# A vision tower's two expert rounds put in one block, with the weight split moved into the mixing stage

**Trace summary.** The page is one execution under the profiler, slowest core; times in us unless marked ns, Lnnn a source line. Parts: engine busy times, 40 slices in busy tenths (PEclk is TensorE's granted clock), DMA queues, the critical chain, the costliest instruction groups (busy, mean ns, idle before and its releaser), DMA issues. The chain is left out here.

```text
span 1305.6 us, 24949 instructions
## 1 busy us (share of the span) xinstructions
PE 984.0 (75%) x8476; PEld 708.6 (54%) x8477; DVE 803.3 (62%) x2064; ACT 561.4 (43%) x1032; POOL 520.9 (40%) x377
## 2 busy tenths in 40 slices
PE   6879997777899988988340599999703369999970
PEld 6855554445578766787340366666503336666640
DVE  6845688885586878444579544444368854444436
ACT  4459885754644565543377133333201123332320
POOL 5830438156644344311268244444206023443420
PEclk9989998988889989999655699999955579999995
DMA  6313421303010000100275011111151011111116
GB/s 226 107 29 95 116 66 23 106 22 86 11 32 6 8 11 22 22 2 1 85 212 162 29 56 56 55 55 56 43 141 50 24 33 53 56 56 56 56 54 200
DMA packets 72115, 84.12 MB, mean 64 GB/s; under 512 B 47840, under 2 KB 52640, under 8 KB 71520
## 3 DMA queue, kind: packets, MB, share of 16 engines
q1 hardware_dynamic: 58016, 43.68, 12.1%
q0 software_dynamic: 8256, 22.56, 5.7%
q10 hardware_dynamic: 5760, 16.78, 4.4%
HBM read 56.45 MB, written 26.53 MB: 64 GB/s over the span
## 5 line engine op out<-in xcount | busy, mean ns | idle before, releaser
L1213 POOL DMA_INDIRECT y_d<-e_ys,e_target x86 | 84.9, 987 | 235.3 <-DVE e_ys L1538 235.3
L1398 ACT ACTIVATE e_gt_h<-ps 128x512 f16<-128x512 f32 x86 | 51.3, 597 | 227.9 <-PE ps L1301 227.9
L1291 PE MATMUL ps<-experts_hi,e_xt_h 128*128 x344 | 132.4, 385 | 0.7 <-ACT e_xt_h L1389 0.5
L1291 PE MATMUL ps<-experts_hi,e_xt_l 128*128 x344 | 132.3, 385 | 0.0
L1291 PE MATMUL ps<-experts_lo,e_xt_h 128*128 x344 | 132.2, 384 | 0.0
L1526 DVE SCALAR_TENSOR_TENSOR e_raw<-ps,e_raw 128x512 f32<-128x512 f32 x86 | 59.5, 692 | 110.1 <-PE ps L1291 110.1
L1204 POOL DMA_INDIRECT e_raw<-zn_d,e_token x86 | 84.2, 979 | 83.5 <-DVE e_target L1505 58.0
L1530 DVE TENSOR_TENSOR e_gt_l<-ps,e_gt_h 128x512 f16<-128x512 f32 x86 | 59.5, 692 | 66.6 <-ACT e_gt_h L1398 66.6
L1311 PE MATMUL ps<-experts_hi,e_gt_h 128*128 x344 | 93.8, 273 | 3.1 <-DVE e_gt_l L1530 3.1
L1311 PE MATMUL ps<-experts_hi,e_gt_l 128*128 x344 | 93.8, 273 | 0.0
L1311 PE MATMUL ps<-experts_lo,e_gt_h 128*128 x344 | 93.8, 273 | 0.0
(11 more groups left out here) (247 smaller groups left out, 3091.4 us busy)
## 6 DMA issues: line engine op xcount, KB each, us to landing
e_raw<-experts_dram ACTq DMA_DIRECT2D x24, 512.0 KB, 3.9
e_wide<-y_d SPq DMA_DIRECT2D x16, 576.0 KB, 4.7
t_xin<-x_dram SPq DMA_DIRECT2D x8, 864.0 KB, 4.6
gram_d<-g_gsb SPq DMA_DIRECT2D x128, 40.5 KB
g_gram<-gram_d SPq DMA_DIRECT2D x4, 1296.0 KB, 5.9
zn_d<-e_wide SPq DMA_DIRECT2D x16, 288.0 KB, 2.7
g_w_out<-rest_dram ACTq DMA_DIRECT2D x16, 256.0 KB, 2.7
w_d<-g_w_out SPq DMA_DIRECT2D x4, 648.0 KB, 3.0
```

What stands on the lines that cost most here:

```text
L1213: nc.gpsimd.indirect_dma_start(m.y_d, bass.IndirectOffsetOnAxis(ap=target[:, q:q + 1], axis=0), ys[q % 2][:], None).then_inc(scattered[q % ...
L1291: last = nc.tensor.matmul(m.ps[:, 2 * p + c, :], x, w[:, bass.ds(e * (KD * FE) + k * FE, FE)], start=(n == 0), stop=(n == 3 * KD - 1))
L1398: nc.scalar.activation(gt_h[:], m.ps[:, GT, :], ACT.Copy).then_inc(gt_hi, 1)
```

**Old kernel.**

| what | value |
|---|---|
| median of 3 runs | 1305.64 us |
| profiled execution, its own time | 1307.31 us |
| profiled execution, span of the trace | 1305.6 us |
| mean granted TensorE clock | 0.869 of full speed |
| PE busy | 984.0 us (75%) |
| DVE busy | 803.3 us (62%) |
| ACT busy | 561.4 us (43%) |
| POOL busy | 520.9 us (40%) |
| DMA moved | 84.12 MB, mean 64 GB/s |
| expert weights, a piece of 512 KB | 24 issues, 3.9 us from issue to landing |
| reading back, a unit of 576 KB | 16 issues, 4.7 us from issue to landing |

**Reference program.**

```python
h = tok(x)
h = h + attn(layernorm(h))
z = layernorm(h)
for _ in range(2):
    z_norm = z * rsqrt(mean(z * z) + 1e-6) * norm_w
    scores = softmax(z_norm @ router_w)              # 8 experts
    vals, idx = top_k(scores, 2)
    vals = vals / (sum(vals) + 1e-9)
    cw = sum(one_hot(idx) * vals)                    # weight of each expert for each token
    mixed = sum_e cw[:, e] * ((silu(z_norm @ w1[e]) * (z_norm @ w3[e])) @ w2[e])
    z = z + mixed
out = h + z
```

**Patch.** Both rounds are written in one block. What it does, by parts:

- The next round's logits are made unit by unit behind the combination of the round before: combine a unit, transpose its rows of z (not the scaled ones), logits in float32 with norm_w multiplied into the router weights, choice of experts for that unit. The scaling by the root comes later, for the softmax and for the rows that are gathered, and ACT does it. norm_w is multiplied into w1 and w3.
- The first round takes its mean squares from the variance of the last norm. The second round's squares are all made by ACT.
- Expert weights are split in units 4 to 7 of the mixing stage: ACT makes the high half, DVE the low half, both are stored to DRAM, and the expert block loads them in 8 DMAs.
- Reading back has 4 buffers for 2; the output is stored from ACT's queue; POOL's addition of the base runs inside the second loop, one unit for each slot.
- In mixing, PSUM banks of the inner matmuls are turned by two, the last units' down projections are divided, and the last batch of solving is ended a unit earlier.

```diff
+        E_UNITS = {4: (0, 3, 7), 5: (7, 10, 14), 6: (14, 17, 21), 7: (21, 24, 24)}
+            def expert_hi(t):                       # ACT, ahead of heads(u + 1)
+                act.wait_ge(e_loaded[t % 3], 16 * (t // 3 + 1))
+                if t >= 3:
+                    act.wait_ge(e_stored[t % 3], 32 * (t // 3))
+                if t < 2 * E:
+                    for k in range(KD):
+                        half = slice(None), slice(k * FE, k * FE + FE)
+                        last = nc.scalar.activation(e_high[t % 3][half], e_raw[t % 3][half], ACT.Copy, scale=m.norm_ws[:, k:k + 1])
+                else:
+                    last = nc.scalar.activation(e_high[t % 3], e_raw[t % 3], ACT.Copy, scale=WS)
+                last.then_inc(e_hi, 1)
+            def expert_lo(t):                       # DVE, around residual(u) and second_norm(u)
+                dve.wait_ge(e_hi, ONE + t + 1)
...
+                    last = nc.vector.scalar_tensor_tensor(e_low[t % 3], e_raw[t % 3], WS, e_high[t % 3], ALU.mult, ALU.subtract)
+                last.then_inc(e_lo, 1)
+            def expert_out(t):                      # SP
+                sp.wait_ge(e_lo, ONE + t + 1)
+                sp.dma_start(m.ehi_d[:, t, :], e_high[t % 3]).then_inc(e_stored[t % 3], 16)
+                sp.dma_start(m.elo_d[:, t, :], e_low[t % 3]).then_inc(e_stored[t % 3], 16)
...
-            if first_round:
-                for t in range(PIECES):
-                    pool.wait_ge(w_split, 2 * t + 2 + stood(w_split))
-                    nc.gpsimd.tensor_tensor(m.experts_lo[:, t, :], raw[:, t % 3, :], m.experts_hi[:, t, :], ALU.subtract).then_inc(w_lo, 1)
+            n = PIECES // PARTS
+            for c in range(PARTS):
+                for dst, src in ((m.experts_hi, m.ehi_d), (m.experts_lo, m.elo_d)):
+                    act.dma_start(dst[:, c * n:(c + 1) * n, :], src[:, c * n:(c + 1) * n, :]).then_inc(w_loaded, 16)
...
+            def turn_over(r, u, b):
+                if r >= 1:
+                    pe.wait_ge(used, u + 1 + since(r - 1)(used))
+                        last = nc.tensor.transpose(m.ps[:, 2 * b + k, j * TT:(j + 1) * TT], m.n1[:, u, j * D + k * 128:j * D + (k + 1) * 128],
+            def logits(r, u, b):
+                for j in range(TPU):
+                    for k in range(KD):
+                        last = nc.tensor.matmul(log_ps[u % 4][:, j * E:(j + 1) * E], zt[b][:, k, j * TT:(j + 1) * TT],
+                                                m.router_w[:, k * E:(k + 1) * E], start=(k == 0), stop=(k == KD - 1))
...
+            for r in range(LOOPS):                  # DVE
+                if r == 0:
+                    first_squares()
+                    for u in range(UNITS):
+                        ins = best(r, u)
+                else:
+                    combine(r - 1, 0)
+                    for u in range(1, UNITS):
+                        combine(r - 1, u)
+                        best(r, u - 1)
+                    later_squares(r)
+                    ins = best(r, UNITS - 1)
+                chain.link(ins)
+                route(r)
+                loop(r)
```

More of the change, by code:

```diff
@@ L555, in feed_down @@
                 pe.wait_ge(a_lo, ONE + u * FC + FC)
-                for j in range(TPU):
+                for j in range(j0, j1):
                     terms = [x for f in range(FC) for x in passes(
@@ L561, in feed_down, with feed_down_last @@
                         last = nc.tensor.matmul(fed_ps[:, j * D:(j + 1) * D], a, b, start=(i == 0), stop=(i == len(terms) - 1))
+                if j1 == TPU:
+                    last.then_inc(y_ready, 1)
+            def feed_down_last(u):
+                pe.wait_ge(y_taken, ONE + u)
+                for f0, f1 in ((0, EARLY), (EARLY, FC)):
+                    pe.wait_ge(a_hi, ONE + u * FC + f1)
+                    pe.wait_ge(a_lo, ONE + u * FC + f1)
+                    for j in range(TPU):
+                        for f in range(f0, f1):
+                            for i, (a, b) in enumerate(passes(at_h[:, f, j * TT:(j + 1) * TT], at_l[:, f, j * TT:(j + 1) * TT],
+                                                              m.w2_hi[:, f * D:(f + 1) * D], m.w2_lo[:, f * D:(f + 1) * D])):
+                                last = nc.tensor.matmul(fed_ps[:, j * D:(j + 1) * D], a, b, start=(j != 1 and f == 0 and i == 0),
+                                                        stop=(j != 0 and f == FC - 1 and i == 2))
                 last.then_inc(y_ready, 1)
@@ L704, in _ @@
                 act.wait_ge(stored[p], UNITS * 128)
+            def expert_hi(t):
[9 more added lines that the diff above has]
+                last.then_inc(e_hi, 1)
             for u in range(UNITS):
+                if u in E_UNITS:
+                    for t in range(E_UNITS[u][0], E_UNITS[u][2]):
+                        expert_hi(t)
                 if u + 1 < UNITS:
@@ L985, in _ @@
                         at_b, at_k = solve(at_b, at_k, SLOT_US)
+            def expert_lo(t):
+                dve.wait_ge(e_hi, ONE + t + 1)
+                if t < 2 * E:
+                    for k in range(KD):
+                        half = slice(None), slice(k * FE, k * FE + FE)
+                        last = nc.vector.scalar_tensor_tensor(e_low[t % 3][half], e_raw[t % 3][half], m.norm_ws[:, k:k + 1], e_high[t % 3][half],
+                                                              ALU.mult, ALU.subtract)
+                else:
+                    last = nc.vector.scalar_tensor_tensor(e_low[t % 3], e_raw[t % 3], WS, e_high[t % 3], ALU.mult, ALU.subtract)
+                last.then_inc(e_lo, 1)
             LATE = BATCHES - 1
@@ L994, in _ @@
                 late = at_b == LATE and u >= 2
+                if u in E_UNITS:
+                    for t in range(E_UNITS[u][0], E_UNITS[u][1]):
+                        expert_lo(t)
                 residual(u)
@@ L998, in _ @@
                 second_norm(u)
-                if late:
-                    at_b, at_k = solve(at_b, at_k, 2.5)
+                if u in E_UNITS:
+                    for t in range(E_UNITS[u][1], E_UNITS[u][2]):
+                        expert_lo(t)
                 if 1 <= u < UNITS - 1:
                     heads(u + 1)
+                if u + 2 >= UNITS:
+                    rows_over(u)
                 if u >= 1:
                     rows_done(u - 1)
-                rows_over(u)
+                if u + 2 < UNITS:
+                    rows_over(u)
                 if u >= 1:
@@ L1147, in phase_moe @@
         assert 4 * D + 4 * FE <= 3 * PIECE
+        BACKS = 4
+        yb = [w.rearrange("p (j c d) -> p j c d", c=2, d=D) for w in
+              [wide[0][:], wide[1][:]] + [cut(i * TPU * 2 * D, TPU * 2 * D)[0:TT] for i in range(2)]]
         gt_h, gt_l = sb("gt_h", [128, FE], F16), sb("gt_l", [128, FE], F16)
@@ L1152, in phase_moe @@
         XT, GT, Y = 4, 5, 6
-        log_ps, pre_ps, cnt_ps = m.ps[0:TT, 4, 0:TILES * E], m.ps[0:TT, 5, 0:E * TILES], m.ps[0:TT, 6, 0:E * TILES]
+        log_ps = [m.ps[0:TT, 4 + b, 0:TPU * E] for b in range(4)]
+        pre_ps, cnt_ps = m.ps[0:TT, 5, 0:E * TILES], m.ps[0:TT, 6, 0:E * TILES]
         who_ps = m.ps[:, 7, 0:Q]
@@ L1163, in _ @@
         def _(sp):
[L1164 to L1175, removed]
@@ L1182, in _ @@
         @block.gpsimd
         def _(pool):
[L1184 to L1190, removed]
-            if first_round:
-                for t in range(PIECES):
-                    pool.wait_ge(w_split, 2 * t + 2 + stood(w_split))
-                    nc.gpsimd.tensor_tensor(m.experts_lo[:, t, :], raw[:, t % 3, :], m.experts_hi[:, t, :], ALU.subtract).then_inc(w_lo, 1)
-                pool.wait_ge(w_lo, PIECES + stood(w_lo))
@@ L1265, in _ @@
-            for n, (c, t0) in enumerate(STEPS):
-                pe.wait_ge(spread_ready, n + 1 + stood(spread_ready))
-                for t in range(TC):
-                    last = nc.tensor.matmul(who_ps, at_row[n % 2][:, t, :], at_tile[n % 2][:, t, :],
-                                            start=(n == 0 and t == 0), stop=(n == len(STEPS) - 1 and t == TC - 1))
-                last.then_inc(spread_used, 1)
-            def expert(q):
-                return nc.tensor.value_load(table[0:1, bass.ds(q, 1)], min_val=0, max_val=E - 1)
@@ new lines, in logits, with slots @@
+                last.then_inc(logit_ready, 1)
+            def slots(r):
+                stood = since(r)
+                pe.wait_ge(picked, 1 + stood(picked))
+                nc.tensor.matmul(pre_ps, m.earlier[:], flat(both[:]), start=True, stop=True)
+                nc.tensor.matmul(cnt_ps, m.all_ones[:], flat(both[:]), start=True, stop=True).then_inc(counted, 1)
+                for n, (c, t0) in enumerate(STEPS):
+                    pe.wait_ge(spread_ready, n + 1 + stood(spread_ready))
+                    for t in range(TC):
+                        last = nc.tensor.matmul(who_ps, at_row[n % 2][:, t, :], at_tile[n % 2][:, t, :],
```

(130 more changed lines are left out.)

598 lines of the change are left out of this document (303 added, 295 removed).

**Estimate beforehand.** TensorE was taken to bound the two unchanged expert loops, DVE and the waits ahead of them the changed stretches. 1305.6 - 40 (first bridge) - 41 (second) - 7 (end) + 8 - 3 (mixing) gave about 1223 us, range 1200 to 1248.

**Effect.** Faster: a run takes 3.3% less time than it did.

The changed kernel takes 1261.9 us (median of 4 runs, 1258.5 to 1263.65) against 1305.2 us before (4 runs): ratio 0.9668, 95% interval 0.9648 to 0.9688. The profiled execution has a span of 1260.8 us and a mean granted TensorE clock of 0.884.

The account below looks back on a forecast made before the run.

Parts of the forecast that it names:

- The second bridge: First combination to second loop: eight units of 2.54 us combining and 0.8 us choice, less 3 us for softmax; gain 41 us.
- the other edits of mixing: In mixing: 3 us given back, for the divided down projections alone.
- 8 us were charged: In mixing: charge for the expert-weight split, as ACT does seven pieces in a row with three buffers.
- mostly hidden: In mixing: 25 us of ACT and as much on DVE, beside a nearly full TensorE, with 8 us charged.
- the way to a slower kernel: In mixing: three buffers make each piece's load and copy serial, 119 us, ending about 1334 us; chance of slower 0.03.
- The first bridge: Mixing's end to first loop: 101.7 us becomes about 59 us; with a little waiting, gain 40 us.
- the estimate of 25 us: In the first bridge: time for eight units of transposes and logits.
- twice the estimate: In the first bridge: loading 12.6 MB of halves at 200 to 250 GB/s takes 50 to 63 us beside it.
- The end: Last combination to span's end: eight units at 2.54 us and a store, 24 us for 31 us; gain 7 us.

**Why the prediction was wrong.**

The kernel became faster by 43.3 us, and the forecast was 82 us, 1223 us in a range of 1200 to 1248. The direction was right. The mixing stage was mis-sized by 29 us: 5 us longer had been forecast, 34.3 us longer was measured. The second bridge was mis-sized by 16 us. (A bridge is the stretch ahead of an expert loop: the first from the last norm of mixing, the second from the first combination of the first round's results, each to the loop's first operation on DVE.) The rest came within 4 us, but for the other edits of mixing, which brought 10.0 us for 3.

**Main cause: the split of the expert weights costs mixing 44.2 us, where 8 us were charged.** The prediction had read that mixing takes on 25 us of ACT and as much of DVE beside a nearly full TensorE, and had taken it to be mostly hidden. That overlap is the step that failed. The work was also more than read, 29.5 us on ACT and 36.8 us on DVE. With only 3 of the 24 pieces split, each stored in eight places, so that the weights aren't the right ones, the kernel took 1219.9 us in one run, 42 us less than with all, and mixing ended at 621.3 us for 665.6. Three things lie in the price. ACT takes its queue in order, and the pieces stood ahead of copies that TensorE waits for. Their buffers are the ones that the last batch is solved in: ACT was free for the first piece at 484.3 us, DVE solved on to 496.7 us, the store of the result followed, and the first piece landed at 503.6 us, after 19.3 us of standing. TensorE had work until 500.6 us and then stood 23.6 us, nearly all of it while ACT and DVE went through the seven pieces. And three buffers didn't cover a block of seven or eight pieces: with the split begun one unit later, without that first wait, ACT stood 42 us for landings in portions of at most 4.6 us, and the kernel took 1262.6 us, no better. (No run had more than three buffers.) In that kernel, with three pieces loaded once and split over and over, mixing ended 17.9 us earlier, and with no piece waiting for a store 7.2 us earlier still. The last 18.4 us are the work of the other 21 pieces, 25.2 us on ACT and 27.4 us on DVE, and their waits for each other. ACT was busy only 58 to 67% of the time between 500 and 580 us in the changed kernel, but it and TensorE alternate: with the pieces spread over three places of each unit the kernel took 1260.7 us, TensorE waited 28.0 us at other matmuls instead, and ACT was still idle 41.7 us for TensorE, as it was with three pieces (37.8 us). That idle time wasn't room for more work in any place tried. The prediction named the buffers as the way to a slower kernel, at 119 us for loads and copies in a row, with a chance of 0.03 for slower; the mechanism came in part, 25 us of loads and waits, and the kernel was faster all the same.

**The second bridge: a gain of 41 us forecast, 25.3 us measured.** The step that failed added DVE's own times, 2.54 us of combination and 0.8 us of choice of experts for each of the eight units of tokens. The period of a unit was 6.63 us: DVE combined unit u, TensorE then transposed it (1.22 us) and made the logits of the unit before behind it in its own order (1.79 us), ACT copied them (0.2 us), and DVE waited 3.3 us for that before it could combine the next. With one combination more ahead of each choice the period was 3.24 to 3.39 us, the bridge 62.6 us for 82.4, and the kernel took 1246.35 us. With that order the gain comes to 45.1 us against the kernel before, near what was forecast.

**The first bridge: a gain of 40 us forecast, 43.2 us measured.** Squares, scaling and split of the weights are gone from it, and the transposes and logits of eight units were done 26 us after mixing's end (691.5 us), near the estimate of 25 us. The loading of the split weights (12.6 MB) was hidden: it ran at 400 to 440 GB/s, about twice the estimate, and was done near 699 us, when the slots were still being computed. One part was in the sum without being named: operations of DVE had been slow beside POOL's split. The filling of e_at_tile took up to 2.44 us a piece before, and 0.505 us after. Before:

```profile
695.72 2.44 DVE L1483 TENSOR_TENSOR e_at_tile<-tile_no,e_tile_f 96x344 f16<-96x344 f32 x1
```

It took 0.505 us before as well in the second round, where POOL was idle, and the prediction had its time from the choice to the loop, 29.7 us, from there. The Trainium skill, "SBUF — State Buffer", section "Who interferes with whom", says that a DVE instruction with two SBUF inputs contends with a GpSimd instruction that reads SBUF; both operations here are of that kind, and in the filling of e_at_tile the trace agrees. The wait doesn't fall on every such instruction: e_at_row, with two SBUF inputs too, took 1.21 to 1.22 us in four of the five cases beside POOL's split, as with POOL idle, and 3.13 us in one.

**The end: a gain of 7 us forecast, 8.1 us measured.** With four buffers for reading back the results the combinations follow one another every 2.50 us, without the waits of 4.6 to 4.9 us for a reading back that stood between them before.

**The other edits of mixing: a gain of 3 us forecast, 10.0 us measured** (631.3 us before, 621.3 us with three pieces split, one profile of each; profiles of kernels with the same mixing differed there by up to 4.0 us). Which of the order of PSUM banks, the divided down projections and the earlier end of solving brought them wasn't tried. The loops themselves, with the scatter and first reading back behind each, gained 2.5 us together.

**What to carry to other kernels.**

Idle time of an engine isn't room: ask what it waits for. Where ACT and TensorE alternate, a share of 60% on ACT can be full: here 25.2 us of ACT's work with what DVE did beside it cost 18.4 us, and the transfers and waits that came with it 25 us more. Price such a move by an experiment with the work left out before the move is made. When stages are interleaved unit by unit across engines, write down one period as a chain through all of them: an engine's own busy time is the period only if each operation's input was asked for a whole unit earlier.

**What the runs showed of the hardware that had not been expected.**

Loading 12.6 MB of halves in 8 DMAs of 1536 KB moved 400 to 440 GB/s for most of its time, a single one landing in 16.4 to 19.6 us (median); the pieces of 512 KB that mixing loaded one by one took 5.5 and 5.8 us (medians by buffer), where the kernel before, which loaded them in the bridge and stored none, had 3.9 us for the same size. With three pieces loaded once and split over and over the stores of 256 KB landed in 2.0 to 2.4 us, for 3.6 to 4.8 us in the changed kernel (medians). The hole in mixing also cost clock behind it. The granted clock is 0.50 (1.2 GHz) over the 20 us in which TensorE was idle, and 0.79 in the mean of the 16 us behind them, in which it was busy 15.8 us; before the change it was 1.00 over 500 to 540 us. Over 484 to 620 us it was 0.84 in the changed kernel and 0.98 with three pieces split. How much of the 44.2 us is this slower clock and how much is waiting wasn't separated. The windows of the changed kernel:

```profile
484.00:500.00 16.00, 16.00 (x165) 15.99 (x164) 12.22 (x60) 0.32 (x1) 0.00 (x0) 1.00 0.11 42
...
504.00:524.00 20.00, 0.00 (x0) 0.00 (x0) 15.55 (x29) 9.97 (x18) 5.83 (x3) 0.50 0.86 285
524.00:540.00 16.00, 15.81 (x101) 11.13 (x102) 8.21 (x22) 12.67 (x21) 8.05 (x7) 0.79 0.49 158
```
